# Phase one of a gated cross-attention and expert layer: another order of the work banks' uses, and router logits with the weights stationary

## The diff under test

It does four things. The logits are made in two steps: `route_blocks` (lt) keeps 32 columns of the router's weights stationary (16 of them zero) and moves the 512 tokens, with each of the four chunks in its own 32 rows of one bank; ScalarE copies that block to SBUF (into the first chunk of x2T, which is no longer needed); then `route_logits` (lg) multiplies it, stationary, by a 128x16 matrix of stacked unit matrices, `sum_blocks`, which adds the four chunks and turns the result back to tokens by experts. The table of uses has three places in a slot now (ahead of the turn, between turn and scores, behind the scores), and its order is another; pv 0 of a group is done at the end of its own pass. The value rows move from ahead of pass 0 to the ends of its slots 0 and 1, and the split of wo moves from slots 0 and 1 to slots 2 and 3. rw_sb is zeroed by POOL ahead of its load, and that load waits for it.

```diff
-    [("pv", 2, 1), ("pv", 3, 1), ("xT", 0, -1), ("lg", 0, 2)],
-    [("O", 0, 1), ("xT", 1, -1)],
+    ([("pv", 3, 1)], [], [("lt", 0, 2)]),
+    ([("O", 0, 1)], [("lg", 0, 2)], [("xT", 0, -1)]),
...
+CYCLE = [u[:2] for slot in SLOTS for place in slot for u in place]
+FIRST_HALF = CYCLE.index(("lt", 0))
+RING_BANK = {u: (i + (i >= FIRST_HALF)) % 2 for i, u in enumerate(CYCLE)}
...
+            sum_blocks = sb("sum_blocks", [P, E])
+        lgT = x2T[:, 0, :]
...
+            sp.wait_ge(rw_cleared, 1)
+            sp.dma_start(rw_sb[:, :, 0:E], rwT.rearrange("(c p) n -> p c n", p=P)).then_inc(small_loaded, 16)
...
+            pool.memset(rw_sb[:], 0.0).then_inc(rw_cleared, 1)
...
+                elif kind == "lt":
+                    await_filled(act, w, "lt", 0)
+                    act.activation(lgT, wbank(w.bank("lt", 0)), ACT.Copy).then_inc(work_drained[w.bank("lt", 0)], 1)
...
-                    if j == 0 and isinstance(g, int) and g == 0:
+                    if j == 2 and isinstance(g, int) and g == 0:
                         act.wait_ge(w_loaded["wo"], 16)
                         act.activation(wo_h[:], raw_w[3], ACT.Copy).then_inc(w_hi, 1)
...
+            def route_blocks(w):
+                await_drained(pe, w, "x2T", TPG - 1)
+                dst = take(w, ("lt", 0))
+                for c in range(DC):
+                    ins = pe.matmul(dst[c * DH:(c + 1) * DH, :], rw_sb[:, c, :], x2T[:, c, :], start=True, stop=True)
+                ins.then_inc(work_filled[w.bank("lt", 0)], 1)
+
             def route_logits(w):
-                await_drained(pe, w, "x2T", TPG - 1)
+                await_drained(pe, w, "lt", 0)
                 dst = take(w, ("lg", 0))
                 for t in range(TPG):
-                    for c in range(DC):
-                        ins = pe.matmul(dst[:, t * E:(t + 1) * E], x2T[:, c, t * P:(t + 1) * P], rw_sb[:, c, :],
-                                        start=(c == 0), stop=(c == DC - 1))
+                    ins = pe.matmul(dst[:, t * E:(t + 1) * E], lgT[:, t * P:(t + 1) * P], sum_blocks[:],
+                                    start=True, stop=True)
...
+                    if j < BATCH and isinstance(g, int) and g == 0:
+                        pe.wait_ge(w_loaded["wv"], 16)
+                        value_rows(w, j)
...
+            dve.tensor_reduce(sum_blocks[:], ident[:].rearrange("p (c e) -> p e c", c=HQ)[:, 0:E, :], AX.X, ALU.add)
...
+                    if j == 3 and isinstance(g, int) and g == 0:
                         dve.wait_ge(w_hi, DC + 2)
                         dve.tensor_tensor(wo_l[:], raw_w[3], f32(wo_h[:]), ALU.subtract).then_inc(wo_split, 1)
```

More of the change, by code:

```diff
@@ L111, in there @@
         return not isinstance(g, int) or 0 <= g - u[2] < G
[L112 to L117, removed]
+    uses = []
+    for j, slot in enumerate(SLOTS):
+        uses += [u[:2] for place in slot for u in place if there(u)]
+        if isinstance(g, int) and g == 0 and j < BATCH:
+            uses.append(("v", j))
+    return uses
+CYCLE = [u[:2] for slot in SLOTS for place in slot for u in place]
+FIRST_HALF = CYCLE.index(("lt", 0))
+RING_BANK = {u: (i + (i >= FIRST_HALF)) % 2 for i, u in enumerate(CYCLE)}
 RING_BANK.update({("v", b): b for b in range(BATCH)})
@@ L237, in build @@
             rb_sb = sb("rb_sb", [P, E])
[L238 removed]
+            rw_sb = sb("rw_sb", [P, DC, DH])
+            sum_blocks = sb("sum_blocks", [P, E])
             wq_h = sb("wq_h", [P, DC, D], F32R)
@@ L703, in step @@
                 for j in range(NHALF):
-                    first, *others = SLOTS[j]
-                    if w.has(first[2]):
-                        use(w, g, *first[:2])
+                    first, amid, after = SLOTS[j]
+                    for kind, i, lag in first:
+                        if w.has(lag):
+                            use(w, g, kind, i)
                     if j < 2 and w.has(1):
@@ L712, in step @@
                         take_pT(g, j - 2)
-                    for kind, i, lag in others:
+                    for kind, i, lag in amid + after:
                         if kind != "q" and w.has(lag):
@@ L718, in step @@
                         exps(g, j, 0)
-                    for kind, i, lag in others:
+                    for kind, i, lag in after:
                         if kind == "q" and w.has(lag):
@@ L946, in step @@
                 for j in range(NHALF):
-                    first, *others = SLOTS[j]
-                    if w.has(first[2]):
-                        use(w, g, *first)
+                    first, amid, after = SLOTS[j]
+                    for u in first:
+                        if w.has(u[2]):
+                            use(w, g, *u)
                     if j < 2 and w.has(1):
@@ L953, in step @@
                         turn_probs(g, j - 2)
+                    for u in amid:
+                        if w.has(u[2]):
+                            use(w, g, *u)
                     if w.has(0):
                         scores(w, g, j)
-                    for other in others:
-                        if w.has(other[2]):
-                            use(w, g, *other)
+                    for u in after:
+                        if w.has(u[2]):
+                            use(w, g, *u)
+                    if j < BATCH and isinstance(g, int) and g == 0:
+                        pe.wait_ge(w_loaded["wv"], 16)
+                        value_rows(w, j)
             w = Work(-1)
@@ L965, in _ @@
                 query(w, c)
-            pe.wait_ge(w_loaded["wv"], 16)
-            for b in range(BATCH):
-                value_rows(w, b)
             pe.wait_ge(kbd_h_ready, 1)
@@ L1357, in step @@
                 for j in range(NHALF):
-                    after_first, after_max, after_scaling, *after_others = SIDE[j]
-                    first, *others = SLOTS[j]
-                    if w.has(first[2]):
-                        drain(w, g, *first)
+                    after_first, after_max, after_all = SIDE[j]
+                    first, amid, after = SLOTS[j]
+                    for u in first:
+                        if w.has(u[2]):
+                            drain(w, g, *u)
                     for name in after_first:
```

33 lines of the change are left out of this document (13 added, 20 removed), and 22 rows, old and new, of tables (SIDE, SLOTS).

## The program it belongs to

```python
x = x + tanh(g_xattn) * attention(layernorm(x), ctx, ctx)     # 2 x 2048 tokens, 512 wide, 16 heads, 128 keys
x2 = layernorm(x)
logits = x2 @ router_w.T + router_b                           # 4096 tokens x 16 experts
vals, idx = top_k(logits, 2); gates = softmax(vals)
...                                                           # capacity 640 per expert, the rest dropped
h = gelu(packed @ w1 + b1); expert_out = h @ w2 + b2          # 512 -> 2048 -> 512
x = x + tanh(g_ffn) * (gates-weighted sum of each token's experts)
```

## The kernel as it stood

| | |
|---|---|
| median of 3 runs | 2058.91 us (2055.24 to 2061.95) |
| the profiled execution | 2057.93 us, its span 2056.3 us |
| mean granted TensorE clock in the span | 0.956 of 2.4 GHz |
| phase one and the hand-over | 0 to 590 us |
| TensorE, VectorE, ScalarE, POOL busy | 1901.8, 1070.6, 1128.2, 628.1 us |
| HBM | 109 GB/s over the span |

### Its profile

The page is one execution under the profiler, slowest core; times in us unless marked ns, Lnnn a source line. Parts: engine busy times, 40 slices in busy tenths (PEclk is TensorE's granted clock), DMA queues, the critical chain, the costliest instruction groups (busy, mean ns, idle before and its releaser), DMA issues.

```text
span 2056.3 us, 30549 instructions
## 1 busy us (share of the span) xinstructions
PE 1901.8 (92%) x9908; PEld 1606.3 (78%) x9909; DVE 1070.6 (52%) x2150; ACT 1128.2 (55%) x2414; POOL 628.1 (31%) x429
## 2 busy tenths in 40 slices
PE   6799999997649999999999999999999999999994
PEld 4577777776539789988988998888888888998893
DVE  5576777765435543365356336645545354337532
ACT  2776666765136554475457447655655555438532
POOL 0333544444330413043122405314133140404403
PEclk9899999998769999999999999999999999999997
DMA  6022112211323534254325525535353343416511
GB/s 220 21 83 72 38 66 77 77 61 62 123 76 137 142 107 113 79 156 138 112 90 170 133 79 155 148 140 136 117 149 107 133 128 112 133 69 182 152 61 26
DMA packets 83987, 225.01 MB, mean 109 GB/s; under 512 B 12577, under 2 KB 13217, under 8 KB 83954
## 3 DMA queue, kind: packets, MB, share of 16 engines
q1 hardware_dynamic: 63042, 181.18, 25.1%
q0 software_dynamic: 20912, 43.42, 10.8%
HBM read 184.04 MB, written 40.52 MB: 109 GB/s over the span
## 4 chain that ended last, share of the span: by engine, by line
PE 80%; DVE 8%; issue 5%; ACT 4%; POOL 2%; DMA 1%; DVEq 0%; POOLq 0%; SPq 0%; ACTq 0%
PE banks L819 14%; PE banks L821 13%; PE banks L820 13%; PE banks L1015 11%; PE banks L1016 11%; PE banks L1017 11%; ACT prob L670 2%; PE banks L917 2%; PE banks L881 2%; PE banks L986 1%; DVE nmax L1197 1%; DVE y_sb L1470 1%; DVE oT_l L1191 1%; DMA slot_table<-entry,dest 1%; POOL slot_table L565 0%
## 5 line engine op out<-in xcount | busy, mean ns | idle before, releaser
L1460 DVE TENSOR_TENSOR h_l<-h_f,h_h 128x768 fp32r<-128x768 f32 (+2 forms) x272 | 253.7, 936 | 658.8 <-ACT h_h L779 658.3
L778 ACT ACTIVATE h_f<-banks,b_cur 128x768 f32<-128x768 f32 (+2 forms) x272 | 235.6, 866 | 471.1 <-PE banks L821 470.9
L819 PE MATMUL banks<-xT_h,w_h 128*128 128x384 f32 (+4 forms) x1344 | 445.2, 331 | 10.4 <-issue 9.8
L821 PE MATMUL banks<-xT_h,w_l 128*128 128x384 f32 (+4 forms) x1344 | 443.8, 330 | 0.0
L820 PE MATMUL banks<-xT_l,w_h 128*128 128x384 f32 (+4 forms) x1344 | 443.5, 330 | 0.0
L631 POOL TENSOR_SCALAR y_w<-y_sb,tab_cur 128x512 f32<-128x512 f32 x80 | 182.3, 2279 | 846.2 <-DVE y_sb L1470 846.2
L1015 PE MATMUL banks<-w_h,h_h 128*128 128x512 f32 (+1 forms) x1008 | 400.3, 397 | 7.0 <-DVE h_l L1460 6.9
L1016 PE MATMUL banks<-w_l,h_h 128*128 128x512 f32 (+1 forms) x1008 | 394.1, 391 | 0.0
L1017 PE MATMUL banks<-w_h,h_l 128*128 128x512 f32 (+1 forms) x1008 | 392.7, 390 | 0.0
L819 PEld LDWEIGHTS banks<-xT_h,w_h 128*128 128x128 f32 x1344 | 254.7, 190 | 37.0 <-issue 11.6
L820 PEld LDWEIGHTS banks<-xT_l,w_h 128*128 128x128 f32 x1344 | 254.9, 190 | 17.0
(11 more groups left out here) (148 smaller groups left out, 2397.8 us busy)
## 6 DMA issues: line engine op xcount, KB each, us to landing
raw_w<-in_w SPq DMA_DIRECT2D x258, 512.0 KB, 4.1
out_rows<-x SPq DMA_DIRECT2D x37, 256.0 KB, 2.1
x_sb<-in_x SPq DMA_DIRECT2D x8, 1024.0 KB, 6.3
xr<-in_x SPq DMA_DIRECT2D x8, 1024.0 KB, 8.3
xn_rows<-xn SPq DMA_DIRECT2D x32, 256.0 KB, 2.0
b_sb<-in_b SPq DMA_DIRECT2D x16, 256.0 KB, 4.3
xg<-xn_rows,tab_next POOLq DMA_INDIRECT x85, 4.6
xn_rows<-x SPq DMA_DIRECT2D x5, 256.0 KB
```

The costliest lines, as they stand in the source:

```text
L778: act.activation(h_f[:, u % 2, cols], h_filling(u)[:, cols], ACT.Gelu, bias=bias)
L819: pe.matmul(dst, ah, bh, start=(i == 0), stop=False)
L821: ins = pe.matmul(dst, al, bh, start=False, stop=(i == n - 1))
L1460: return dve.tensor_tensor(h_l[:, u % 2, cols], h_f[:, u % 2, cols], f32(h_h[:, u % 2, cols]), ALU.subtract)
```

## A guess before measuring

TensorE was taken to set phase one's pace. Savings of 25 us in five looped passes, 1.5 in pass 1, 5.5 in pass 7, 8 in the first and 3.5 in the last sum to 43.5: 2015 us, range 1992 to 2042.

## Timing with the edit

Change in run time: -2.6%.

| | before | after |
|---|---|---|
| median | 2060.43 us (2055.24 to 2062.44, 4 runs) | 2005.75 us (2001.98 to 2007.73, 4 runs) |
| ratio | | 0.9736, 95% interval 0.9712 to 0.9760 |
| the profiled execution's span | 2056.3 us | 2000.2 us |
| mean granted TensorE clock | 0.956 | 0.972 |

The change saves 54.7 us by the medians. The forecast was 2015 us, 43.5 less than before, with a range of 1992 to 2042.

What follows compares the result with a forecast made beforehand.

Steps and rivals of the forecast that it cites:

- every sign named as showing it right: Pass 53 to 56 us, clock 1.00, 1.4 to 2 idle before lt, first turn near 54.5, half 6's turn near 90.
- What bounds the kernel; the stage: Phase one's loop: TensorE sets the pace, busy 281 of 298.11 us in passes 2 to 6; VectorE is next.
- The clock's fall goes: Phase one's passes: clock stays full once the 16-column stretch shrinks from 3.6 to under 1 us behind O 0.
- the -1.4 against -1.5: Pass 1: the clock of 0.97 over 51.73 us was counted as 1.5 us of loss to be saved.
- A pass of 54.6: 50.6 of work and 4.0 of waits: Passes 2 to 6: waits of 1.7 before lt, 0.9 at the turn, 1.4 at O 2 and O 3; 25 us saved.
- Logits, 2.8 of work down to 1.9: Each looped pass: the block and four small products replace sixteen, taking TensorE's work from 51.5 to 50.6 us.
- Rival A: Passes 2 to 6: all waits go, a pass comes down to 50.6 us, total 1990 us; chance 0.15.
- ScalarE's new copy at nothing: Each looped pass: copying the packed block, 0.6 us on ScalarE, costs nothing; uncovered it is 0.5 a pass.
- First pass, 8: Start up to pass 1: moving the value rows and wo's split saves 8 us, bounds 6.5 and 9.5.
- Pass 7, 5.5: Pass g = 7: 5.0 of clock loss (0.91 over 55.76 us) and shorter logits, 5.5 us saved.
- Last passes, 3.5: Last logits and passes of phase one: the new logits save 3.5 us, bounds 0 and 6.
- Phase two, 0: Phase two isn't touched, so nothing saved there.

Runs made afterwards that it cites:

- e2: Kernel before with the new logits alone (block and small products), old table of uses and old places; 2023.54 us, ratio 0.9818.
- e1: Changed kernel with its new order of uses, but the sixteen 16-column logits products where the block stood; 2020.14 us, ratio 0.9808.
- e4: Changed kernel with three unused VectorE reductions ahead of pv 3's low part, lengthening the wait before the block; 2044.26 us in one run.
- e8: Changed kernel with one unused VectorE reduction ahead of pv 3's low part; 2019.61 us.
- e9: Changed kernel with POOL's bias add cut in two: tiles 0 to 2 where all stood, tile 3 behind slot 4's scatter; 2013.91 us, ratio 0.9766.
- e10: Changed kernel with pv 3 drained earlier, root steps later, and POOL's bias add cut in two, tile 3 behind slot 4's scatter; 2003.90 us, ratio 0.9720.
- e5: Changed kernel with POOL adding the bias tile by tile, one behind each of slots 0 to 3; 2007.72 us, ratio 0.9759.
- e11: Changed kernel with pv 3 drained earlier, root steps later, and POOL's bias add cut in two, tile 3 behind slot 2's scatter; 1992.92 us, ratio 0.9675.
- e3: Changed kernel with the value rows ahead of pass 0 and wo's split in slots 0 and 1, as before; 2011.84 us, ratio 0.9762.
- e7: Changed kernel with the bias added tile by tile on POOL, pv 3 drained earlier and root steps later; 2002.16 us, ratio 0.9718.

## Looking back

### Why the prediction was right, and where its sizes were off

The time lay within 10 us of the forecast, and every sign named as showing it right came: the clock, the wait before the block, the first turn (55.27), pass 1's start (91.59). The steps, one by one:

*What bounds the kernel; the stage.* Right: 53.6 of the 56.1 us between the spans are in phase one and the hand-over, and each stage that the sum gave a term became shorter.

*The clock's fall goes.* It went, in all of passes 2 to 6 and in passes 1 and 7, where the clock was 0.97 and 0.91. For pass 1 no run shows that the change did it: e2 has the old table there and a clock of 1.00 too, and takes 49.36, less than the changed kernel's 50.38. So the -1.4 against -1.5 is luck. The reason given was one, a stretch of 16-column products behind waits; it turned out to be two, and the prediction didn't say that either is enough. e1 has the products without the long waits and e2 the waits without the sixteen products, and both keep the fall in three passes of five. The place of the fall was misread too: it was put at 229.9, from a window that averages over 6 us. Cut at the end of the logits, the rows of the kernel before show full clock over all sixteen products, and the fall with O 0:

```profile
227.97:231.53 3.56, 3.56 (x32) 3.56 (x33) 0.90 (x2) 2.20 (x14) 2.10 (x3) 1.00 0.02 3
231.53:235.96 4.43, 4.43 (x14) 3.43 (x14) 0.63 (x5) 0.00 (x0) 0.00 (x0) 0.61 0.00 0
```

The prediction drew on the Trainium skill, TensorE: Matmul & The Clock Gate, section A second HAM failure mode: psum-queue depth-cycling. By its rule small gaps between groups on cycled banks bring the clock down again and again. The traces of the kernel before and of e4 agree, and so do some passes of e2, e8, e9 and e10. The changed kernel and e5 don't. In e5 a gap of 2.5 us stays in most passes; in the changed kernel gaps of 1.4 to 1.5 us stay in each, with 0.5 more in most, and the granted clock is 1.00 from 141.97 to 457.39.

*A pass of 54.6: 50.6 of work and 4.0 of waits.* The sum was nearly right (54.1 in passes 4 to 6, 54.25 in pass 3) and both terms were off. The waits are 2.5: 1.51 before the block (1.7), 0.51 at the turn (0.9), 0.26 at O 3 and 0.20 at pv 1 (1.4 for O 2 and O 3). The work is then 54.1 - 2.5 = 51.6, and e11 gives the same, 52.13 - 0.51 = 51.6. With two waits or four the rest is the same. The forecast's work was a sum of start-to-start distances from rows of one pass, and it was 1.0 too small: turn and scores of a slot take 2.45 in the changed kernel (0.87 and 1.58), not 2.28. That the two errors hid each other is luck.

*Logits, 2.8 of work down to 1.9.* Mis-sized: the 2.8 rests on the misread fall. At full clock the sixteen products take 3.5 (3.56 in the row above, 3.48 in e1 from 323.42 on), and the new ones 1.8 (1.00 and 0.81). The change takes away 1.7 us of products a pass, nearly twice the 0.9 of the forecast.

*Rival A.* It counted on 50.6 for a pass without waits; e11, with 0.5 of waits left, has 52.1.

*ScalarE's new copy at nothing.* No wait in the five passes is released by it.

*First pass, 8.* It was -6.2. The move of the value rows and wo's split gave 7 to 8 (e3), as worked. The rest is no more than what the clock makes of these 35 us from one execution to the next: e2, with the old start, is 2.4 us ahead of the kernel before at pass 1.

*Pass 7, 5.5.* Mis-sized: it was 9.8. The clock's 5.0 and 0.5 for the logits were counted, but not the waits, which go in this pass too. e2's pass 7, at clock 1.00, takes 49.04, the changed kernel's 46.00: 3.0 of the missing 4.3 come from the order.

*Last passes, 3.5.* Mis-sized: it was 7.6. The last logits came out as worked (from their start to the counts 9.84 before, 7.73 after, 2.1 less; forecast 2). But the group before has its logits in pass 8 at a lowered clock too (0.72), 4.95 us at 519.57 before and two short pieces after, and from pass 8's first turn to the last logits it is 49.17 before, 41.74 after. With the logits alone it is 43.26, with the order alone 47.41, so most of this is the logits'. The hand-over behind the counts took 2.0 more (28.0 before, 30.0 after), nearly all of it in TensorE's wait for the first tokens; that wait is 25.7 to 29.6 us in the traces of this study, so the 2.0 is scatter as far as is known.

*Phase two, 0.* It isn't touched, and the 2.5 us between the two spans can't be told from its own scatter: idle put down to "issue" is 9.8 before and 5.9 after, in products that both have alike, and e1, with the changed kernel's phase two, takes 1465.4 us for it, nearly as long as the kernel before (1465.9).

### What to carry to other kernels

Where the clock falls once a pass, take away the waits and the thin products together: each half alone kept the fall in three passes of five here and gave about 37 to 40 us of the 55. After a change of order, walk the queue of the engine that drains the tightest bank, as the wait before the block was found: moving 0.6 us of ScalarE and three pieces of VectorE gave 9.7 us more. And before cutting or moving an instruction of POOL, look at what VectorE does at that moment.

### What the hardware showed that was not expected

A VectorE instruction of four numbers a partition lasts up to 2.33 us, not 0.17, beside a POOL instruction on SBUF, and ends within 0.05 us of POOL's; the 2.33 lasted over two POOL instructions in a row. A longer one is held too: a norm (L1190, 128x512) takes 1.26 at 266.38 in the changed kernel, beside POOL's multiply, and 0.55 at 264.12. It hits f32 tensor-scalar work from SBUF to SBUF (L1171, L1172, L1190) and tensor-tensor work with both operands in SBUF (L1184 of e7, L1297 of e9), and not statistics (0.70), maxima of a bank (1.17 to 1.23), or the low parts made from a bank and one SBUF operand (0.64 to 0.75). The Trainium skill, page SBUF — State Buffer, section SBUF: two separate sides, states it as an exclusive lock on a port pair that VectorE and POOL share: whichever begins first has it for its whole instruction, and on VectorE's side operations with two SBUF inputs, against a POOL operation that reads SBUF, or in a two-port fast form ask for it. By that rule e5's loss in slot 1 and e9's in slot 4 would follow, and the traces agree with it at 0.4 to 2.2 us a place; the prediction had counted such instructions at their length alone. Whether L1171, L1172 and L1190, with one SBUF input each, run in a fast form no run here shows. And in e9 the order of the starts is not as the rule has it: the last of the four adds begins at 285.81, 0.5 us ahead of POOL's recorded start (286.34), and lasts until POOL's end (1.87 us for 0.2) all the same. That it is held there is shown by e11, where POOL's add stands elsewhere and the four take 0.84; who began first is open.
